# A macaron transformer block: the second sequence's first x load is issued one group earlier

## The edit

The last feed-forward phase of a sequence issues the x load of the next sequence's group 0 right after it has issued the store of its own group 0, and keeps the mark of that load. The first phase of the next sequence takes the mark instead of issuing the load.

```diff
             "qext": [],
+            "xpre": [],
         }
...
                 if g == 0 and pre_marks is None and is_p1:
-                    xw = load_x_group(s, 0)
+                    if gates.get("xpre"):
+                        xw = gates["xpre"][0]
+                        gates["xpre"] = []
+                    else:
+                        xw = load_x_group(s, 0)
                     ln_stats(tiles, [xw], [xw, ("sV", 1)])
...
                     w.dma("sync", dst, stream[:, g * TPG:(g + 1) * TPG, :], "dO",
                           wait=[w.g("sV")])
                     gates["store"][g % 2] = w.g("dO")
+                    if g == 0 and s + 1 < NSEQ:
+                        gates["xpre"] = [load_x_group(s + 1, 0)]
```

## The computation

```python
def _L0_ffn_ref(x, W1, b1, W2, b2):
    def _quantize(W):
        gamma = jnp.mean(jnp.abs(W))
        return jnp.clip(jnp.round(W / (gamma + EPS)), -1.0, 1.0)
    h = jax.nn.relu(jnp.einsum('bsd,fd->bsf', x, _quantize(W1)) + b1)
    return jnp.einsum('bsf,df->bsd', h, _quantize(W2)) + b2

# x: (16, 2048, 1024) f32, d_ff = 4096
x = x + 0.5 * _L0_ffn_ref(_layernorm(x, axis=-1), L0_ffn_W1, L0_ffn_b1, L0_ffn_W2, L0_ffn_b2)
x = x + _L0_attn_ref(_layernorm(x, axis=-1), L0_attn_w_q, L0_attn_w_k, L0_attn_w_v)
x = x + 0.5 * _L0_ffn_ref(_layernorm(x, axis=-1), L0_ffn_W1, L0_ffn_b1, L0_ffn_W2, L0_ffn_b2)
```

## The kernel as it stood

| what | value |
|---|---|
| two timed executions | 3516.24 and 3728.62 us (median 3622.43 us) |
| the profiled execution, its own time | 3429.03 us |
| its span, slowest core (core 4) | 3427.4 us |
| spans of the eight cores | 3394.6 to 3427.4 us |
| mean granted TensorE clock of the cores | 0.887 to 0.891 of full speed |
| TensorE matmuls busy | 2655.8 us, 77% of the span |
| VectorE, ScalarE busy | 822.8 us, 644.8 us |
| waits of the L424 matmuls for aw<-w1q | 82.8 us |
| stream<-x | 4 loads of 4 MB, median 23.7 us to landing |
| out<-stream | 4 stores of 4 MB, median 15.6 us to landing |

### One profiled run, no edit

How to read it: one execution, slowest core, us unless ns; L and a number is a source line. 1 busy time by engine, 2 the same in 40 slices (tenths; PEclk the granted TensorE clock), 3 DMA queues, 4 the chain that set the end, 5 groups by cost and what they waited for, 6 DMA issues and landing times.

```text
span 3427.4 us, 41489 instructions; the slowest of 8 cores (3394.6 to 3427.4 us)
## 1 busy us (share of the span) xinstructions
PE 2655.8 (77%) x16160; PEld 1576.8 (46%) x16308; DVE 822.8 (24%) x1279; ACT 644.8 (19%) x1125; POOL 12.6 (0%) x22
## 2 busy tenths in 40 slices
PE   0048197997975667998994998999886566999998
PEld 0023075475432223475483467468332232467466
DVE  2154313213223222311212222221412322221110
ACT  5513002112112112201201211220221212121100
POOL 0000000000000000000000000000000000000000
PEclk7579599999988789999997999999898788999999
DMA  6987610222100001212213131120210000121221
GB/s 207 298 269 235 219 50 38 86 75 50 26 0 0 0 0 50 99 50 87 93 68 123 62 136 50 53 91 31 50 24 1 0 0 25 62 87 63 98 87 74
DMA packets 72922, 267.10 MB, mean 78 GB/s; under 512 B 4898, under 2 KB 29731, under 8 KB 60452
## 3 DMA queue, kind: packets, MB, share of 16 engines
q1 hardware_dynamic: 64772, 235.08, 20.0%
q0 software_dynamic: 7968, 29.36, 3.6%
HBM read 243.45 MB, written 33.55 MB: 81 GB/s over the span
## 4 chain that ended last, share of the span: by engine, by line
PE 71%; DMA 10%; DVE 7%; ACT 7%; issue 4%; SPq 1%; DVEq 0%; another core or an unknown queue 0%; ACTq 0%
PE pY L483 26%; PE pA L424 16%; PE pT L424 7%; PE pY L661 5%; PE pA L598 4%; PE pA L537 3%; PE pA L580 3%; PE pA L559 3%; DVE ssum L316 2%; ACT amid L371 2%; DMA stream<-x 2%; DMA stream<-w1t 2%; DMA stream<-w2t 2%; PE pY L488 2%; DMA w2q<-amid 1%
## 5 line engine op out<-in xcount | busy, mean ns | idle before, releaser
L483 PE MATMUL pY<-aw,abig 128*128 128x256 bf16 x8192 | 950.2, 275 | 117.3 <-DMA aw<-w2q 79.2
L483 PEld LDWEIGHTS pY<-aw,abig 128*128 128x128 bf16 x8192 | 786.2, 98 | 243.5 <-issue 121.0
L424 PE MATMUL pA<-amid,aw 128*128 128x512 bf16 x2728 | 631.8, 386 | 103.0 <-DMA aw<-w1q 82.8
L424 PEld LDWEIGHTS pA<-amid,aw 128*128 128x128 bf16 x2816 | 278.8, 99 | 440.5 <-issue 119.7
L493 DVE SCALAR_TENSOR_TENSOR stream<-pY,stream 128x256 f32<-128x256 f32 x256 | 108.7, 425 | 863.1 <-PE pY L488 862.9
L661 PE MATMUL pY<-abig,aw 128*128 128x512 bf16 x524 | 177.7, 491 | 178.3 <-ACT aw L653 159.1
L424 PE MATMUL pT<-amid,aw 128*128 128x512 bf16 x1280 | 289.3, 379 | 0.0
L446 ACT ACTIVATE abig<-pA,b1r_sb 128x512 bf16<-128x512 f32 x198 | 136.0, 687 | 585.3 <-PE pA L424 582.0
L319 ACT ACTIVATE sqs<-stream 128x1024 bf16<-128x1024 f32 x96 | 101.4, 1057 | 734.7 <-DVE stream L493 479.8
L441 DVE TENSOR_SCALAR abig<-pA,b1r_sb 128x512 bf16<-128x512 f32 x154 | 115.6, 751 | 459.3 <-PE pA L424 456.6
L598 PE MATMUL pA<-abig,aw 128*128 128x512 bf16 (+3 forms) x630 | 153.8, 409 | 86.2 <-DVE stream L670 39.8
(11 more groups left out here) (68 smaller groups left out, 1202.2 us busy)
## 6 DMA issues: line engine op xcount, KB each, us to landing
aw<-w1q SPq DMA_DIRECT2D x56, 1024.0 KB, 4.8
aw<-w2q SPq DMA_DIRECT2D x28, 2048.0 KB, 8.1
stream<-x SPq DMA_DIRECT2D x4, 4096.0 KB, 23.7
stream<-w1t SPq DMA_DIRECT2D x32, 512.0 KB, 10.5
stream<-w2t SPq DMA_DIRECT2D x32, 512.0 KB, 7.8
out<-stream SPq DMA_DIRECT2D x4, 4096.0 KB, 15.6
amid<-w1t SPq DMA_DIRECT2D x16, 512.0 KB, 8.9
aw<-w1t SPq DMA_DIRECT2D x16, 512.0 KB, 9.3
```

What stands on the lines that cost most here:

```text
L424: w.op("tensor", lambda e, stat=stat, bk=bk, ci=ci, hf=hf: e.matmul(bk[:], stat, xlng[:, 0, ci, hf * 512:(hf + 1) * 512], start=(ci == 0), ...
L483: w.op("tensor", lambda e, stat=stat, bank=bank, buf=buf, fc=fc: e.matmul(bank[:, 0:256], stat, buf[:, fc, :], start=(fc == 0), stop=False ...
```

## On the chip

Run time stayed within half a per cent, down by 0.35%.

Over 27 executions of the kernel before and 30 of the changed one the medians are 3426.1 and 3413.54 us; the ratio of the changed kernel to the one before is 0.9965, with a 95% interval of 0.995 to 0.9979. That is 12 us (0.0035 x 3426), clear of the noise and far inside 2%.

The account below looks back on a forecast made before the run. The prediction took the x load to bound the turn of the sequences: 29.4 us gained less about 19 us at group 0's end, some 10 us off 3429 us, gives 3420 us; range 3400 to 3620 us.

Parts of the forecast that it names:

- The gain: Turn from sequence 0 to 1: VectorE's 29.4 us wait for x disappears because x is loaded a group earlier.
- the weight load behind the second store: Turn of the sequences: first w1q load lands some 19 us after the turn, inside TensorE's 23.8 us, and sets nothing.
- The price: End of group 0, same phase: TensorE, already waiting 9.8 us for w1q, is delayed about 19 us more.
- SyncE standing still until the store lands: End of group 0: w1q loads are held until the store lands, 15.8 us after its issue; counted as 15.8 - 0.7.
- 3 us more behind x than behind the store: End of group 0: w1q lands 3 us later, from a 4 MB read's 18.7 us against the store's 15.8 us.
- Contention: Experiments' rival, end of group 0: 4 MB read delays w1q whoever issues it; wait 15 us or more; no chance given.
- The way to a slower kernel: End of group 0: w1q lands 30 us or more after issue, TensorE returns at low clock; about 3435 us.

## Looking back

### Why the prediction was right

The cause of the small gain: the early x load takes away the wait for x at the turn of the sequences (26.8 us on the mean of the eight cores), and it gives 14.2 us of that back at the end of the group before, because its 4 MB stand in the DMA queue ahead of the first weight load that TensorE needs there. With x moved behind the first two weight loads, in the same queue, the kernel took 3398.25 us, ratio 0.9913 to the kernel before; with x in front the ratio is 0.9965.

The forecast was 3420 us for the profiled execution, 10 us less than before. It took 3415.72 us after 3429.03 us, 13 us less. The range of 3400 to 3620 us holds the kernel before as well, so that the time falls inside it says little; what supports the forecast are the two waits.

- **The gain, forecast 29.4 us: right in kind.** The forecast was that VectorE's wait for x disappears and that the weight load behind the second store, forecast at some 19 us, would be hidden under 23.8 us of statistics and transposes. In the changed kernel the statistics follow the last addition at once, TensorE starts 23.6 us later on core 5, and the last thing it waits for (2.30 us) is ScalarE's copy; the weight loads behind the second store landed in 15.4 to 16.5 us on the eight cores. The 29.4 us were taken from the slowest core alone, where the wait was longest; over the eight cores it was 24.7 to 29.4 us, mean 26.8.
- **The price, forecast 19 us: right in kind, too large.** TensorE's wait for the first weight load rose from a mean of 8.2 to 22.4 us, that is by 14.2 us. The forecast sum was 15 us for SyncE standing still until the store lands, 1 us for issues, and 3 us because the weight load would land that much later behind x than it had behind the store. The first two terms were nearly right: the weight load was issued 14.1 us later than before, against 16 us forecast (means of the eight cores).
- **The mis-sized term: 3 us more behind x than behind the store.** It measured nothing. From the issue of the first weight load to TensorE's first matmul it was 17.0 us behind the store and 17.0 us behind x, on the mean of the eight cores; single cores gave 15.4 to 18.8 us. The 3 us came from a 4 MB read that took 18.7 us on one core (16.4 to 18.7 us on the eight, mean 17.2). That read had a 1 MB weight load issued 0.6 us ahead of it in the same queue. The early x load, with nothing ahead of it, landed in 12.9 to 15.5 us, mean 14.4, and the 4 MB store just before it took a mean of 14.0. So the 3 us fit the 1 MB ahead and not a slower read; no run took that 1 MB away alone.
- **Luck in the sum.** The gain was forecast 2.6 us too large and the price 5 us too large. The two errors partly cancelled: 10 us forecast, 12.6 us on the means of the waits.
- **Which part of the price is real.** The prediction charged the price to the hold of SyncE and took the place behind 4 MB as given, since the weight load had stood behind the store's 4 MB before. The sum holds only because hold and x come together. With the hold alone and no x behind the store, the weight load needed 5.6 us to TensorE's start instead of 17.0, and TensorE's idle time was 9.4 us, 1 us more than before. With the same hold and 2 MB of x in front it was 16.8 us, with 4 MB 22.4 us. From the store's issue to the first matmul the means are 17.6 us before, 18.8 us with the hold alone and 31.8 us with x in front. The hold by itself costs about 1 us, the 4 MB of x in front 13 us.
- **Contention is not the cause.** With the x load issued by GpSimd at the same landing of the store, behind the weight loads, the wait was 8.9 us and the kernel took 3400.17 us, ratio 0.9921. The Trainium skill says in "DMA: Bandwidth & Descriptors", section "Issuing engines are not separate DMA queues", that DMAs of all issuing engines run on the same 16 DMA engines and that a second issuer saves only issue time, usually a small one. The trace agrees on the engines: from 1592 to 1612 us of core 0 the queue of GpSimd took 62.0% and that of SyncE 20.6% of the time of the same 16 engines. What the second issuer changed was who stood at the wait for the store, and so the order of issue, and that took 13.5 us off TensorE's wait (22.4 - 8.9); here this was more than issue time. The 0.7 us left against the 8.2 us of before are all that sharing could have cost.
- **The way to a slower kernel did not come.** It needed a weight load that lands 30 us or more after its issue and a slow return of TensorE. The first two loads took 15.7 to 18.7 us on the eight cores. While TensorE stood idle after the change the granted clock was 0.50 (1.2 GHz), and the first 10 us of matmuls after it (1616 to 1626 us, core 5) ran at a mean of 0.84, against 0.79 in the first 10 us after the shorter idle time before (1598 to 1608 us, core 4). Over the eight cores the first run of matmuls took a mean of 8.9 us before and 9.0 us after, so the longer wait cost next to nothing more in clock.

### What to carry to other kernels

When a transfer is moved earlier, look at what it now stands in front of, not only at what it waits for: in an in-order queue its bytes delay the next load that an engine is already waiting for, here by 13 us for 4 MB. Put a prefetch behind the loads that are needed next; here two loads further down the same queue took the wait from 22.4 back to 8.9 us, and the weight load after them was due only when x had landed or nearly so. A standing issuer costs little by itself (1 us here) when what it would issue would have waited behind the same bytes.

### What the runs showed of the hardware

The 4 MB store and the 4 MB read took the same time, though one core alone suggests otherwise. Busy time of each engine by stretch for the changed kernel, core 5 (the last three columns are granted TensorE clock, DMA share and GB/s); the first stretch is the store alone, the second x and the two weight loads:

```profile
1586.00:1600.00 14.00, 6.58 (x64) 4.55 (x64) 5.86 (x8) 9.38 (x16) 0.00 (x0) 0.71 0.89 301
1601.00:1615.00 14.00, 0.00 (x0) 0.00 (x0) 0.00 (x0) 0.00 (x0) 0.00 (x0) 0.50 0.99 389
```

On this core the store's stretch has 301 GB/s and the reads' 389 GB/s. On core 7 it is the other way round (393 GB/s from 1564.5 to 1575.2 us for the store, 347 GB/s from 1577.0 to 1590.2 us for the reads), and the mean landing times of the eight cores are 14.0 us for the store and 14.4 us for x. What makes one core's transfer faster than another's wasn't tried.

The landing time of a 4 MB load of x went with what stood ahead of it in the queue: 12.9 to 15.5 us with nothing ahead (changed kernel, eight cores), 16.4 to 18.7 us with a 1 MB load issued 0.6 us ahead, 23.9 to 28.7 us right behind a 4 MB store (the load at the turn, before the change). A median over loads, such as the page's 23.7 us, describes none of them.
